# Order of TensorE's opening work, and which queue issues the late loads, in a token and scan kernel on eight cores

### What is the reference?

```python
p = patches(x)                                   # (32, 196, 768), patches of 16 x 16 x 3
y = layernorm(p, ln1_g, ln1_b) @ W + bias        # to 256 columns
y = layernorm(y, ln2_g, ln2_b)
h = concat([y, txt], axis=1)                     # 273 tokens
xs = rms(norm(h)[:, ::2]) * g_norm               # every second token
x_proj, gate = split(xs @ w_in.T + b_in)
def step(s, xt):                                 # 137 steps, one after the other
    s = tanh(s * A + xt[:, :, None] * Bm)
    return s, s @ Cm.sum(0) + Dv * xt
h = h + repeat(scan(step, x_proj) * silu(gate) @ w_out.T + b_out, 2)
h = h + (silu(norm(h) @ wg.T) * (norm(h) @ wu.T)) @ wd.T
```

### Which lines change?

TensorE multiplies zeros 10 times at the start instead of 18, then spreads the rows, then makes the first weight sums; the six zeros that followed are gone. ScalarE clears the second diagonal buffer in the order 0, 1, rows, 2, sums, bias, 3 instead of 0, rows, 1, sums, bias, 2, 3. The transfers of `bias_r`, of the raw rows of the two second halves and of `out_w` are issued at the end of ScalarE's setup; the latter three were in SyncE's list. In SyncE's list the turned patches of half (0, 1) now come ahead of the raw rows of half (1, 0).

```diff
-WARM_START, WARM_LOAD, WARM_NORM, WARM_SPREAD = 18, 6, 22, 6
+WARM_START, WARM_NORM, WARM_SPREAD = 10, 22, 6
...
             sc.activation(idle[:, 0:1], half_th[:, 0:1], ACT.Silu)
-            clear_second(sc, 0, 1)
+            clear_second(sc, 0, 2)
             sc.wait_ge(s_rows_ps, 1)
             sc.activation(rows[:, 1:3, :].rearrange("e a d -> e (a d)"), PRE[0:EVEN, 0:2 * D], ACT.Copy).then_inc(s_rows, 1)
+            clear_second(sc, 2, 3)
             sc.dma_start(ident[:, :], unit).then_inc(s_ident, 16)
-            sc.dma_start(bias_r[:, :], b_out.to_broadcast([BIAS_ROWS, D])).then_inc(s_bout, 16)
-            clear_second(sc, 1, 2)
             sc.wait_ge(s_sums_ps, 1)
             sc.activation(sums[:, :], EMB[0:2, 0:D], ACT.Copy).then_inc(s_sums, 1)
             sc.wait_ge(s_bias, 1)
             sc.activation(tok_bias[:, :], Y[0:EVEN, 0:D], ACT.Copy).then_inc(s_row, 1)
-            clear_second(sc, 2, CLEARS_ACT)
+            clear_second(sc, 3, CLEARS_ACT)
...
             for j in range(DB):
                 sc.activation(in_w[:, j, :], in_w[:, j, :], ACT.Copy, scale=tab[:, T_NORM + j:T_NORM + j + 1]).then_inc(s_in, 1)
+            for g in range(2):
+                load_half_raw(sc, g, 1)
+            sc.dma_start(bias_r[:, :], b_out.to_broadcast([BIAS_ROWS, D])).then_inc(s_bout, 16)
+            sc.dma_start(out_w[:, :, :], w_out).then_inc(s_wout, 16)
...
                 sp.dma_start(a_sb[:, :], A).then_inc(s_a, 16)
+                load_half(sp, 0, 1)
                 load_half_raw(sp, 1, 0)
-                load_half(sp, 0, 1)
                 load_half(sp, 1, 1)
-                load_half_raw(sp, 0, 1)
-                load_half_raw(sp, 1, 1)
-                sp.dma_start(out_w[:, :, :], w_out).then_inc(s_wout, 16)
...
                 keep_warm(pe, UP, WARM_START)
-                weight_sums(pe, 0)
                 spread_rows(pe)
-                keep_warm(pe, UP, WARM_LOAD)
                 for n in range(W_PIECES):
-                    if n >= 1:
-                        weight_sums(pe, n)
+                    weight_sums(pe, n)
                     for k in w_piece(n):
                         tensor_stage(pe, "embed", 0, k, False)
```

### What did one profiled run look like?

How to read it: one execution, slowest core, us unless ns; L and a number is a source line. 1 busy time by engine, 2 the same in 40 slices (tenths; PEclk the granted TensorE clock), 3 DMA queues, 4 the chain that set the end, 5 groups by cost and what they waited for, 6 DMA issues and landing times.

```text
span 235.7 us, 7400 instructions; the slowest of 8 cores (234.3 to 235.7 us)
## 1 busy us (share of the span) xinstructions
PE 216.6 (92%) x2974; PEld 145.3 (62%) x2974; DVE 171.7 (73%) x461; ACT 149.5 (63%) x405; POOL 95.8 (41%) x192
## 2 busy tenths in 40 slices
PE   8998859998989898899998999999999999999992
PEld 4467636654556454567754687557775666656791
DVE  7448777868977888666788767987678678775642
ACT  5365235688898998565776757766657766665230
POOL 6022358173655344702437612184307242264440
PEclk9999985999999999999999999999999999999999
DMA  6984269952100120000020001110000200000102
GB/s 154 250 230 129 54 145 301 263 170 38 54 3 4 39 34 0 3 3 0 26 44 10 4 3 35 28 38 3 3 0 28 43 17 21 21 0 3 36 3 60
DMA packets 12081, 13.55 MB, mean 57 GB/s; under 512 B 7621, under 2 KB 9096, under 8 KB 12045
## 3 DMA queue, kind: packets, MB, share of 16 engines
q1 hardware_dynamic: 10585, 10.38, 17.7%
q0 software_dynamic: 432, 2.36, 3.5%
q10 hardware_dynamic: 1028, 0.31, 0.8%
HBM read 10.80 MB, written 2.24 MB: 55 GB/s over the span
## 4 chain that ended last, share of the span: by engine, by line
PE 64%; DVE 18%; ACT 9%; issue 5%; POOL 3%; DVEq 0%
PE U L1128 17%; PE Y L1143 12%; DVE U L652 9%; ACT h L906 5%; PE PRE L1216 4%; PE EMB L1191 4%; PE UP L1270 3%; PE POSTS L1298 3%; PE POSTS L1299 3%; PE GATE L1270 3%; ACT excess L916 3%; PE EMB L1235 2%; PE UP L1078 2%; PE UP L1271 2%; PE GATE L1271 2%
## 5 line engine op out<-in xcount | busy, mean ns | idle before, releaser
L652 DVE TENSOR_TENSOR U<-h,U 128x256 f32<-128x256 f32 x274 | 114.7, 426 | 40.3 <-ACT h L906 36.9
L906 ACT ACTIVATE h<-U 128x256 f32<-128x256 f32 x274 | 104.5, 383 | 55.0 <-PE U L1128 49.9
L1128 PE MATMUL U<-x_diag,b_st 128*128 128x64 f16 x1096 | 83.2, 200 | 11.5 <-DVE U L652 7.4
L1128 PEld LDWEIGHTS U<-x_diag,b_st 128*128 128x128 f16 x1096 | 58.3, 99 | 49.0 <-DVE U L652 38.9
L1143 PE MATMUL Y<-h,read_st 128*32 128x128 f32 x1096 | 59.3, 289 | 0.1
L1143 PEld LDWEIGHTS Y<-h,read_st 128*32 128x32 f32 x1096 | 21.7, 109 | 8.6 <-ACT h L906 0.4
L1068 POOL CAST act_h<-act 128x400 f16<-128x400 f32 (+3 forms) x15 | 7.6, 507 | 23.1 <-DVE act L838 23.1
L1191 PE MATMUL EMB<-w_st,x_in 128*100 128x256 f32 (+1 forms) x48 | 15.6, 408 | 0.0
L1298 PE MATMUL POSTS<-down_w,act_h 128*100 128x256 bf16 (+3 forms) x60 | 15.3, 280 | 0.0
L1299 PE MATMUL POSTS<-down_w,act_l 128*100 128x256 bf16 (+3 forms) x60 | 15.0, 275 | 0.0
L1270 PE MATMUL UP<-fx_h,up_w 128*128 128x200 f16 (+3 forms) x60 | 14.8, 254 | 0.2 <-DVE act L838 0.2
(11 more groups left out here) (185 smaller groups left out, 332.5 us busy)
## 6 DMA issues: line engine op xcount, KB each, us to landing
w_st<-W SPq DMA_DIRECT2D x2, 384.0 KB, 5.6
gate_w<-w_gate POOLq DMA_DIRECT2D x1, 768.0 KB, 11.8
up_w<-w_up POOLq DMA_DIRECT2D x1, 768.0 KB, 15.4
down_w<-w_down POOLq DMA_DIRECT2D x1, 768.0 KB, 16.6
x_in<-xT SPq DMA_DIRECT2D x1, 624.0 KB, 12.4
raw<-xtok SPq DMA_DIRECT2D x1, 624.0 KB
x_in<-xT SPq DMA_DIRECT2D x2, 300.0 KB, 10.6
raw<-xtok SPq DMA_DIRECT2D x2, 300.0 KB
```

Of the source, the lines that this page charges most:

```text
L652: dve.tensor_tensor(U[p][:, 0:PART].rearrange("p (l b) -> p l b", b=B), h[:, before % RING, cols_of(p)].rearrange("p (l b) -> p l b", b=B) ...
L906: sc.activation(h[:, t % RING, cols_of(p)], U[p][:, 0:PART], ACT.Tanh, scale=1.0 / U_SCALE).then_inc(squashed, 1)
L1128: mm = pe.matmul(U[p][:, k * CHUNK * B:(k + 1) * CHUNK * B], b_st[:, c, :], x_diag[g % 2][:, c, :, tb:tb + B], start=False, stop=True, ski ...
```

### How fast was the old version?

| | us |
|---|---|
| time, median of 3 runs | 237.7 (237.66 to 237.85) |
| the profiled execution's own time | 237.54 |
| its span on the slowest core | 235.7 |
| spans of the eight cores | 234.3, 235.7, 235.5, 235.1, 235.7, 235.4, 235.7, 234.7 |
| busy, TensorE / VectorE / ScalarE / GpSimd | 216.6 / 171.7 / 149.5 / 95.8 |

### What did the forecast say?

The prediction took TensorE's chain of waits before the first norm as the bound. Six zeros removed (0.76 us) and the spread moved earlier, partly offset by the low clock, gain 0.5 to 1.0 us: 237.0 us, range 236.2 to 238.3.

### Did it help?

The edit cost 0.86% of the run time.

The changed kernel takes 239.72 us (239.39 to 240.25, 4 runs) against 237.69 us beside it: a ratio of 1.0086, interval 1.0067 to 1.0106. It is slower by 2.0 us. The profiled execution took 239.39 us; its longest span is 237.6 us, on core 7. In a few executions, also of the kernel before, the cores of one die run at a lower granted clock and the time is 2 to 4% longer; ratios and intervals leave these out.

A forecast was written before the change was run, and what follows sets the result against it.

The forecast's parts named there:

- A shift of the opening: After VectorE's first norm at 14.95 us, pieces follow within about 0.05 us, so a head start should reach the end.
- The six zeros gone: On TensorE's opening chain, removing the six later zeros was to save 0.76 us.
- The row spread nearly doubles in length: In TensorE's opening, the spread, about 1.5 us, moved ahead, was to take up to 2.9 us at the low clock.
- ScalarE's longer list: ScalarE's added clears and four transfer issues, some 2 us, were to end near 19 us, before the transpose at 20.88.
- the moved transfers: The late raw rows and output weights were said to be first used after 28 us.
- the instant of the rise: In TensorE's opening, slow cores were to stay at the low clock until about 7.2 us.
- The gain of 0.5 to 1.0 us: On TensorE's opening chain, second sums were to end near 11.3 or about 11.7 us instead of 12.25.
- its strongest way to a slower kernel: TensorE idles between zeros, done at 3.3 us, and rows; clock rises near 10.6 us, kernel ends at 238.5 us.
- The order of rows and sums: In TensorE's opening, the spread moves where eight zeros stood, before the table's transfer lands at about 5.0 us.
- the two cases of 4 and 4.8 us: Norm rows landing near 4 us end the second sums near 11.3 us; landing at 4.8 us, about 11.7.

### Why was the prediction wrong?

**The main cause.** In the changed kernel TensorE's clock rises from its low level (1.2 GHz) to its high one (2.4 GHz) late on every core: between 10.1 and 12.9 us, by the durations of its matmuls, instead of between 3.9 and 7 us. Before, eighteen zeros and six weight sums ran without a break from 1.1 us on, and every core had risen when the sums ended, at 7.3 us or sooner. The change parts this stretch in two ways: ten matmuls of zeros end at 3.4 us and TensorE can start on the rows only at 4.4 to 4.8, and the spread of the rows, 2.8 us long at the low clock, then stands ahead of the sums. With TensorE's edits alone the kernel took 240.07 us, with everything else alone 237.48. Both ways cost by themselves: with eighteen zeros, hence no idle time, rows first took 240.39 us and sums first 237.62; with sums first, ten zeros instead of eighteen took 242.16. Mending one of the two alone is no cure: with rows first and the idle stretch filled with eight more matmuls of zeros, of a thin shape, the median was 240.14 us.

**The sum, from the rows.** Core 1 of the kernel before ends its second sums at 12.25 us, core 7 of the changed kernel at 14.28 (by the start of the row that follows). Of these 2.03 us, the start (4.70 instead of 5.07) gives -0.37, the row spread (2.78 instead of 1.47 us) +1.31, the first sums (2.65 instead of 2.27) +0.38, the six zeros -0.66, the first product (2.76 instead of 1.39) +1.37. The latest first norm of any core moves by the same 2.03 us, from 15.02 to 17.05 us, and the median time too, from 237.69 to 239.72. That these agree to the hundredth is chance: between the two profiled executions the time moved by 1.85 us and the longest span by 1.9.

**What held.** A shift of the opening does reach the end: as a mean of the eight cores the first norm came 1.76 us later and the spans grew by 1.8 us. The six zeros gone were worth about 0.7 us on the chain; but with eighteen zeros and the sums first again, so that of TensorE's changes only they stay gone, the time was 237.62 us, no gain that can be measured. The row spread nearly doubles in length when it runs at the low clock (2.8 instead of 1.5 us), as the prediction said. ScalarE's longer list and the moved transfers did no harm: alone they gave 237.48 us, and the write and return of the diagonal, from issue to the scan's first matmul, took 8.1 us before and 7.8 after, as a mean of eight cores.

**The step that failed.** For its sum the prediction took the instant of the rise, about 7.2 us, as fixed, whatever TensorE did before it, and had nearly all of the first sums and the whole first product at the high clock. That instant hangs on what ran before. The first sums stayed at the low level on all eight cores, and a part of the product, on core 7 nearly all of it, on seven. The gain of 0.5 to 1.0 us turned into a loss of 2.0. The prediction named a late rise as its strongest way to a slower kernel, and put the loss at 0.8 us with the rise near 10.6 us; it came up to 2.3 us later than that. It named only the idle time between zeros and rows as the reason (1.0 to 1.3 us, measured). The order of rows and sums, which costs 2.8 us where there is no idle time at all, it counted as a gain. The rows could be used at 4.4 to 4.8 us, between the two cases of 4 and 4.8 us that it worked out, so that term did not fail.

**Cores differ within one execution.** With eighteen zeros and rows first, the same eighteen matmuls took 3.50 us on core 2, whose clock rose inside them, and 4.02 us on core 5, whose clock did not; and this decides the time, because the slowest of eight cores sets it. The Trainium skill, "TensorE: Matmul & The Clock Gate", Part 1, describes a gate that halves TensorE's clock by default and that activity releases, and says that the number of slow matmuls varies from run to run with the gate's phase at the start. The traces agree in that the number differs, here from core to core. That activity releases the gate they bear out only in part: on that core 5 TensorE had no gap from 1.11 us on, and row spread, sums and product all ran at the low level, up to about 13.3 us.

**Left open.** Why the clock stays low behind the row spread is open. A likely reason is that its matmuls have a single row of weights. With the rows spread over 128 partitions instead of one, and ten zeros, the clock rose 2.9 to 5.9 us after the start of the spread, against 5.4 to 8.2 us in the changed kernel, and the product ran at the high clock on six cores of eight instead of one. But that edit also let TensorE start on the rows only at 5.3 to 6.9 us, behind a longer idle stretch, and the kernel took 241.04 us. A single row of weights doesn't bar the rise either: with sums first and ten zeros the clock rose within the first 0.8 us of the spread on three cores.

### What carries over to other kernels?

Matmuls of zeros ahead of a load aren't only filler: they are worth what the clock does to all that follows. Before taking some away or moving another piece of work between them, read from the matmuls' own durations when the clock rises on each core, and keep TensorE's work up to that instant as it is, its order too: here both a break and another order delayed the rise. When all eight cores count, look at the latest core, since five cores 2 us faster bring nothing if three are 2 us slower.

### What did the runs show of the hardware?

- In the first microseconds the granted clock of the profile stood at 1.00 on all cores while the same six matmuls took 1.46 us on core 0 and 2.28 on core 6; only the durations show the level there.
- Cores of one execution rise at different instants: with eighteen zeros and rows first, five cores by about 5.1 us and three at 13.0 to 13.3 us, with spans of 233.6 and 238.2 us at the ends.
- A clock that had risen fell again after a short idle stretch. With eighteen zeros and the rows spread over 128 partitions, core 7 rose inside the zeros and then waited 2.2 us for the rows; the second part of the spread took 1.06 us (0.59 at the high level), the sums 2.55, and the granted clock between 5 and 10 us was 0.78.
- Continued work alone was not enough. With eighteen zeros and rows first, TensorE had no gap from 1.11 us on, yet the clock of core 5 stayed low through zeros, row spread, sums and product, and rose at about 13.3 us. In the changed kernel, without a gap from 4.7 us on, that of core 7 rose at about 12.9 us.
- Matmuls of zeros with a result of two partitions were followed by the rise on all eight cores of one execution, so a thin result didn't prevent it there.
- A transfer of 3 KB in one piece, issued at 1.19 us beside loads of 384 and 624 KB, landed 3.37 us later on core 7 of the changed kernel. Issued at 1.90 us, behind a clear, it let TensorE start as late as 7.0 us.
